# A vision tower on one core: uncentred weights for the first two tiles, and a third accumulating transfer with a new order of products in the second stage

### What is the reference?

```python
# tokens: 64 images x 36 patches of 768 values -> 37 tokens of 256
y = layernorm(patches, ln1_w, ln1_b) @ lin_w + lin_b
y = concat(cls, layernorm(y, ln2_w, ln2_b)) + pos
h = y + attention(norm(y))                 # 16 heads of 16
# feed-forward, on hn = norm(h)
q   = (hn @ Wq)  ->  2 x 4 heads x 64
sim = q . keys                             # 2 x 4 heads x 64 keys
top 8 keys of each side, top 8 of the 64 pairs of each head, softmax over them
experts = sum over picked pairs of share * silu(hn . down[pair]) * up[pair]
mlp     = silu(hn @ Wg + bg) * (hn @ Wu + bu) @ Wd + bd
out = h + mlp + experts
```

### What was edited?

In the first stage the first two tiles multiply by weights with the gain but not centred (`first_hi`, `first_lo`); the mean's part is taken off afterwards (`off` holds column sum times mean times rstd, less the bias). The column sums and the bias row come from one product with a 33-column operand and are spread over the partitions by two products of one row. Centred weights are made later, for the third tile on. The folding of the similarity weights moves behind the first tile's product, and uses both halves of the array's rows. The bias rows arrive ready in three loads instead of twelve.

In the second stage a third accumulating transfer adds the upper half of `coef` onto the lower one, `coef` has two buffers, 8 transposes a tile are left (16 in the last tile), the transposed coefficients lie in the banks of `ps_u`, pair sums are done two heads at a time, `epair` has two buffers in place of four, and the order of the work on TensorE, VectorE and ScalarE is new.

```diff
 def embed(t, j, u):
-    if not late(t, 1):
-        fold_bias()
+    add, sign = lin_bias, ALU.add
+    if not late(t, NU):                      # NU = 2
...
+        dve.scalar_tensor_tensor(off[:, :], colsum[0:C, :], mr[:, t:t + 1], lin_bias[:, :],
+                                 ALU.mult, ALU.subtract).then_inc(off_ready, 1)
+        dve.wait_ge(off_ready, t + 1)
+        add, sign = off, ALU.subtract
     dve.wait_ge(lin_ps, t + 1)
     dve.wait_ge(rstd1_ready, t + 1)
     dve.scalar_tensor_tensor(y[:, :], ps_l[0:C, 0:D], rstd[:, 0, u:u + 1], add[:, :],
                              ALU.mult, sign).then_inc(y_ready, 1)
...
 def linear(t, j, u):
...
+    w_hi, w_lo = (lin_hi, lin_lo) if late(t, NU) else (first_hi, first_lo)
     for k in range(KP):
         if not late(t, 1) and k % KG == 0:
-            pe.wait_ge(lin_lo_ready, k // KG + 1)
+            pe.wait_ge(first_lo_ready, k // KG + 1)
+        elif late(t, NU) and not late(t, NU + 1) and k % KG == 0:
+            pe.wait_ge(lin_lo_ready, k // KG + 1)
+        if not late(t, 1) and k == KG:
+            spread_rows()
...
 def pair_sums(t, half):
+    heads = slice(2 * half, 2 * half + 2)
+    if t:
+        dve.wait_ge(q["high_done" if half else "low_done"], 16 * t)
+    dve.tensor_tensor(pair[:, heads, :, :], ...)        # two heads in one instruction
...
+def add_halves(t):
+    pool.wait_ge(q["low_done"], 16 * (t + 1))
+    pool.wait_ge(q["high_done"], 16 * (t + 1))
+    pool.dma_start(coef[:, t % 2, 0, :], coef[:, t % 2, 1, :],
+                   accum_op=ALU.add).then_inc(q["full_done"], 16)
...
 def transpose_coef(t):
-    if t + 2 < 2 * NP:
-        pe.wait_ge(q["gate_ready"], t + 3)
-    for half in range(2):
+    if t + 3 < 2 * NP:
+        pe.wait_ge(q["up_ready"], t + 4)
+    last = t == NB - 1
+    if not last:
+        pe.wait_ge(q["full_done"], 16 * (t + 1))
+    for half in range(1 + last):
...
 # VectorE, second stage
 for t in range(-1, NB + 1):
-    top_keys(t) top_pairs(t) best_pairs(t) relative(t)   mlp(t + 1)
-    pair_sums(t, 0) pair_sums(t, 1) head_sums(t) pair_sums(t, 2) log_sum_exp(t) pair_sums(t, 3)
-    weights(t - 1)   split_hid(t + 1)   pick(t, 0..3) rest_of(t)   result(t - 1)   split_hfT
+    weights(t - 1)   mlp(t + 2)
+    top_keys(t + 1) top_pairs(t + 1) best_pairs(t + 1) relative(t + 1)   split_hid(t + 2)
+    pair_sums(t + 1, 0) head_sums(t + 1)   result(t - 1)   log_sum_exp(t + 1) pair_sums(t + 1, 1)
+    pick(t + 1, 0..3) rest_of(t + 1)   split_hfT   stats
 # ScalarE, second stage
-    round_hfT gates(t + 1) expert_silu(t + 1) norm_f exp_best(t) round_hid(t + 1)
-    log_sums(t) shares(t, 0..3) ups(t + 2) copy_sims(t + 1)
+    gates(t + 2) copy_sims(t + 1) expert_silu(t + 2) norm_f exp_best(t + 1) round_hid(t + 2)
+    log_sums(t + 1) shares(t + 1, 0..1) ups(t + 3) round_hfT shares(t + 1, 2..3)
 # TensorE, second stage
-    mlp_out(t - 1) experts(t + 2) transpose_coef(t - 1) ups_product(t + 2)
-    similarities(t + 1) experts_out(t - 1) transpose_pair gates_product(t + 2)
+    ups_product(t + 2) transpose_pair mlp_out(t - 1) gates_product(t + 2)
+    similarities(t + 1) transpose_coef(t - 1) experts(t + 2) experts_out(t - 1)
```

More of the change, by code:

```diff
@@ L48 @@
 EPS = 1e-5
+NU = 2
 BIG = 65536.0
@@ L117, in vit_tower @@
         mask_moved = sem("mask_moved")
-        rep_ready = sem("rep_ready")
+        rows_ps = sem("rows_ps")
+        rows_ready = sem("rows_ready")
+        spread_ps = sem("spread_ps")
+        w_bias = sem("w_bias")
         bias_ready = sem("bias_ready")
@@ L163, in vit_tower @@
             lin_f = sp_("lin_f", [128, KP, D])
-            lin_c = sp_("lin_c", [128, KP, D])
             mask_f = sp_("mask_f", [128, 2 * C + 2 * HB * C])
[L166 to L169, removed]
+            wqf = sp_("wqf", [2 * RET, PH, D])
+            keys = sp_("keys", [2 * RET, PH, NK])
+            ln1_wb = sp_("ln1_wb", [128, KP, QR + 1])
+            rows_sb = sp_("rows_sb", [QR + 1, D])
+            ones_f = sp_("ones_f", [QR + 1, 128])
+            first_hi = sp_("first_hi", [128, KP, D], F32R)
+            first_lo = sp_("first_lo", [128, KP, D], F32R)
+            colsum = sp_("colsum", [128, D])
+            off = sp_("off", [C, D])
+            mr = sp_("mr", [C, NU])
         down_hi = sb("down_hi", [128, KD, NE], F32R)
@@ L418, in vit_tower @@
             rstd1_ready = sem("rstd1_ready")
+            mr_ready = sem("mr_ready")
+            off_ready = sem("off_ready")
+            colsum_ready = sem("colsum_ready")
             rstd2_ready = sem("rstd2_ready")
@@ L463, in vit_tower @@
             loads_mask = [(mask_f[r * QR:r * QR + 4, :], I["mask"]) for r in range(NQ)]
[L464 to L471, removed]
+            loads_rows = [(ln2_w[:, :], I["ln2_w"]), (pos_add[:, :], I["ln2_b_cls"]), (pos[:, :], I["pos"])]
             loads_b = [
@@ L518, in _ @@
                 load_x(0, 0, 0)
-                load_xT(1, 0, 1)
-                load_x(1, 0, 1)
                 for dst, src in ((wqf[:, :, :], I["wqf"]), (keys[:, :, :], I["keys"])):
                     sp.dma_start(dst, src).then_inc(w_sim, 16)
+                load_xT(1, 0, 1)
+                for dst, src in loads_rows:
+                    sp.dma_start(dst, src).then_inc(w_b, 16)
+                load_x(1, 0, 1)
                 for dst, src in loads_a2:
                     sp.dma_start(dst, src).then_inc(w_a, 16)
[L525 to L530, removed]
                 load_x(2, 1, 0)
@@ L784, in body @@
                         aggregate(st2_ready, mv2, st2, mv2_ready, t2, u2)
+                    if has(2) and not has(1):
+                        split_xT(*tile_at(j, u, 3))
                     if has(0):
@@ L794, in body @@
                         tokens(*tile_at(j, u, 2))
-                    if has(3):
+                    if has(2) and not has(1):
+                        bf16_masks()
+                    if has(3) and (has(1) or not has(2)):
                         split_xT(*tile_at(j, u, 3))
+                    if has(3) and not has(2):
+                        low_linear()
                     if has(2):
@@ L800, in body @@
                         values(*tile_at(j, u, 1))
+                    if has(1) and not has(0):
+                        low_centred()
                     if has(3):
@@ L819, in body @@
                         aggregate(st1_ready, mv1, st1, mv1_ready, t3, u3)
+                    if has(3) and not has(2):
+                        fold_bias()
+                    if has(2) and not has(1):
+                        centre()
                 fold_gain()
@@ L839, in round_weights, with round_centred, copy_rows @@
                     for k in range(0, KP, KG):
+                        act.wait_ge(fold_ready, k // KG + 1)
+                        act.activation(first_hi[:, k:k + KG, :], lin_f[:, k:k + KG, :],
+                                       ACT.Copy).then_inc(first_hi_ready, 1)
+                def round_centred():
+                    for k in range(0, KP, KG):
                         act.wait_ge(centred, k // KG + 1)
-                        act.activation(lin_hi[:, k:k + KG, :], lin_c[:, k:k + KG, :],
+                        act.activation(lin_hi[:, k:k + KG, :], lin_f[:, k:k + KG, :],
                                        ACT.Copy).then_inc(lin_hi_ready, 1)
+                def copy_rows():
+                    act.wait_ge(rows_ps, 1)
+                    act.activation(rows_sb[:, :], ps_o[0:QR + 1, 0:D], ACT.Copy).then_inc(rows_ready, 1)
                 def round_wide(hi, w):
@@ L891, in body @@
                             round_weights()
+                            copy_rows()
+                        if has(2) and not has(1):
                             round_simw()
+                            round_centred()
                     if has(1):
@@ L1025, in fold_similarities @@
                     for k in range(KD):
-                        for n in range(2 * PH):
-                            i = pe.matmul(ps_s[:, k, n * NK:(n + 1) * NK], wqf[:, n, k * 128:(k + 1) * 128],
-                                          keys[:, n, :], start=True, stop=True)
+                        for n in range(PH):
+                            for e in range(2):
+                                half = slice(e * RET, (e + 1) * RET)
+                                i = pe.matmul(ps_s[:, KD * e + k, n * NK:(n + 1) * NK],
+                                              wqf[half, n, k * 128:(k + 1) * 128], keys[half, n, :],
+                                              start=True, stop=True)
                     i.then_inc(simw_ps, 1)
@@ L1165, in _ @@
                     sp.wait_ge(h1_stored[u], 16 * ((NA + 1 - u) // 2))
-                for t in range(-2, NB + 1):
-                    if 4 <= t + 6 < NB:
-                        load_h(t + 6)
+                for t in range(-3, NB + 1):
+                    if t + 7 < NB:
+                        load_h(t + 7)
                     if t >= 1:
@@ L1187, in add_heads @@
```

(180 more changed lines are left out.)

191 lines of the change are left out of this document (90 added, 101 removed).

### Where does the old version spend its time?

One profiled execution on the slowest core, in us unless ns is written; L12 is line 12 of the kernel. 1 busy time (PEld: TensorE's weight loads), 2 busy tenths in 40 slices (PEclk: granted clock), 3 DMA queues, 4 the chain that ended last, 5 costly groups with the idle time before them and its releaser, 6 DMA issues.

```text
span 660.2 us, 16531 instructions
## 1 busy us (share of the span) xinstructions
PE 624.2 (95%) x6320; PEld 565.5 (86%) x6320; DVE 555.0 (84%) x1157; ACT 386.7 (59%) x697; POOL 232.7 (35%) x431
## 2 busy tenths in 40 slices
PE   4799999999999999796999999999999999999977
PEld 3678888888888887686989999999999999999975
DVE  4476878888888888754999999999999999999994
ACT  2226353536353536527877777777777777777640
POOL 1155757565656566720222112122222221101110
PEclk9779999999999999898899999999999999999989
DMA  8472222121212111003333333444444433333430
GB/s 255 111 303 76 68 61 88 52 94 51 95 49 97 49 55 40 14 10 123 65 70 76 72 69 71 86 88 89 89 88 88 89 69 64 62 64 66 81 79 13
DMA packets 25683, 53.30 MB, mean 81 GB/s; under 512 B 3782, under 2 KB 14320, under 8 KB 24928
## 3 DMA queue, kind: packets, MB, share of 16 engines
q1 hardware_dynamic: 19744, 33.56, 15.9%
q0 software_dynamic: 5184, 18.88, 15.7%
q10 hardware_dynamic: 704, 0.19, 0.2%
HBM read 28.87 MB, written 4.85 MB: 51 GB/s over the span
## 4 chain that ended last, share of the span: by engine, by line
PE 51%; ACT 2%; DVE 1%; issue 1%; DVEq 0%; ACTq 0%
PE ps_o L1457 10%; PE ps_s L217 5%; PE ps_s L218 5%; PE ps_s L216 5%; PE ps_s L1446 5%; PE ps_yl L216 3%; PE ps_yl L218 3%; PE ps_yl L217 3%; PE ps_o L1431 3%; PE ps_o L1433 3%; PE ps_o L1432 3%; PE ps_x L259 1%; PE ps_x L260 1%; PE ps_x L261 1%; PE ps_x L248 1%
## 5 line engine op out<-in xcount | busy, mean ns | idle before, releaser
L1188 POOL DMA_DIRECT2D coef<-pair x36 | 31.8, 882 | 254.1 <-DVE pair L1252 214.3
L604 POOL TENSOR_TENSOR diag<-nident,mx 112x448 bf16<-112x448 f32 x88 | 85.0, 988 | 32.6 <-DVE mx L698 32.6
L1388 ACT ACTIVATE epair<-pair,neg_lse 128x1024 f32<-128x1024 f32 x76 | 81.2, 1141 | 17.8 <-DVE neg_lse L1231 17.8
L1239 DVE TENSOR_TENSOR pair<-sims 128x1024 f32<-128x1024 f32 x76 | 91.3, 1224 | 0.0
L1457 PE MATMUL ps_o<-up,wT 128*128 128x256 f32 x304 | 71.5, 390 | 5.0 <-DVE wT L1283 5.0
L865 ACT ACTIVATE kT<-ps_x,bk 128x112 f32<-128x112 f32 x44 | 13.2, 350 | 102.8 <-PE ps_x L1010 102.8
L1457 PEld LDWEIGHTS ps_o<-up,wT 128*128 128x128 f32 x304 | 59.4, 196 | 14.6 <-DVE wT L1283 5.5
L1341 ACT ACTIVATE gate<-ps_s,bg 128x256 f32<-128x256 f32 (+1 forms) x80 | 30.5, 469 | 53.6 <-PE ps_s L218 53.6
L698 DVE TENSOR_REDUCE mx<-ps_s 112x4 f32<-112x448 f32 x88 | 49.9, 610 | 3.3 <-PE ps_s L963 2.6
L216 PE MATMUL ps_yl<-hfT_hi,down_lo 128*128 128x256 f32 (+1 forms) x160 | 47.1, 294 | 5.4 <-ACT silu L1352 5.4
L1252 DVE SCALAR_TENSOR_TENSOR pair<-pair,best,epair 128x1024 f32<-128x1024 f32 x38 | 48.6, 1279 | 0.0
(11 more groups left out here) (153 smaller groups left out, 1946.5 us busy)
## 6 DMA issues: line engine op xcount, KB each, us to landing
coef<-pair POOLq DMA_DIRECT2D x36, 512.0 KB, 5.0
xT<-in_xT SPq DMA_DIRECT2D x22, 336.0 KB, 4.4
xin<-in_x SPq DMA_DIRECT2D x22, 336.0 KB, 4.7
hx<-h_dram SPq DMA_DIRECT2D x19, 128.0 KB, 3.8
hr<-h_dram SPq DMA_DIRECT2D x19, 128.0 KB, 3.4
h_dram<-h SPq DMA_DIRECT2D x21, 111.0 KB
out<-hr SPq DMA_DIRECT2D x18, 128.0 KB, 1.9
down<-in_down SPq DMA_DIRECT2D x1, 1024.0 KB, 7.7
```

Of the source, the lines that this page charges most:

```text
L604: pool.tensor_tensor(diag[0:C, heads, :], nident[:, :].unsqueeze(1).to_broadcast([C, HB, C]), mx[:, heads].unsqueeze(2).to_broadcast([C, H ...
L1239: dve.tensor_tensor(pair[:, n, :, :], sims[:, t % 2, 0, n, 0:XR].unsqueeze(2).to_broadcast([128, XR, NK]), sims[:, t % 2, 1, n, :].unsquee ...
L1388: act.activation(epair[:, n, :, :], pair[:, n, :, :], ACT.Exp, bias=neg_lse[:, n:n + 1]).then_inc(q["epair_ready"], 1)
```

### What were the times without the change?

| | before |
|---|---|
| median of three runs | 661.64 us (661.11 to 662.29) |
| profiled execution | 662.02 us |
| its span | 660.2 us |
| TensorE busy in the span | 624.2 us (95%) |
| VectorE busy | 555.0 us (84%) |
| ScalarE busy | 386.7 us (59%) |
| mean granted TensorE clock | 0.974 |
| accumulating transfers `coef<-pair` | 36 of 512.0 KB, 5.0 us from issue to landing |

### Faster or slower?

Change in run time: +6.9%.

The changed kernel takes 708.2 us (705.1 to 709.9, four runs) against 661.96 us before: 1.0695 times as long, with a 95% interval of 1.0659 to 1.0731.

What follows compares the result with a forecast made beforehand. The prediction took TensorE to set the second stage's pace, almost level with VectorE after the change. From 661.6 us it took 12.6 for the second stage and 5 for the start, giving 644 us, range 634 to 655.

Steps and rivals of the forecast that it cites:

- the two engines are then almost level: Second stage: TensorE at 17.75 us a tile and VectorE at 17.65 less 0.17 for the negation, so about 18.0 with small waits.
- The gain itself: Second stage: half the coefficient transposes go, 0.95 us a tile on TensorE, giving a gain of 0.7 us a tile.
- the 12.6 of my sum: Second stage: a gain of 0.7 us a tile on 18 tiles, 12.6 us in all.
- the window of 37.40 us: Second stage before the change: a two-tile window with TensorE busy throughout, VectorE for 35.30 us, read as 18.7 us a tile.
- The rival that I named: Second stage: extra transfers slow one another, TensorE waits 2.5 us a tile, losing 45 us; about 685 us, chance of slower 0.05.
- The start: First stage: on uncentred weights the first tile's product starts near 13.5 us, 7 us sooner; 5 us of gain kept.

### Why was the prediction wrong?

I forecast 644 us, between 634 and 655, with a chance of 0.93 for faster. The kernel became 46 us slower.

**The main cause.** The new order of the second stage closes a ring over three engines, and a tile (from one start of the instruction that multiplies the coefficients with the silu to the next) cannot be shorter than one turn of it: TensorE's product for the experts, ScalarE's silu of it, then on ScalarE a norm, a table load, an exponential and the rounding of the gated hidden block, then VectorE's split of that block with the pair sums and the residual sum behind it, then TensorE's next product for the output, which writes the bank that this sum empties, and behind that the next experts' product. The rounding needs nothing from the silu; it only stands behind it. With the rounding put ahead of the silu, and nothing else altered, the changed kernel takes 660.0 us instead of 708.2, and a steady tile 17.35 us instead of 20.14.

**The step that failed** is "the two engines are then almost level, so I expect small waits on each other and about 18.0 us a tile". I added up what each engine has to do in a tile and took the greater sum, with a little for waits, for the tile's time. That holds only if no chain through several engines, each in its own order, comes back to its start in the next tile later than that. In the changed kernel VectorE waited 2.1 us a tile for the rounding, TensorE 1.6 us a tile for the residual sum. The diff's new orders were enough to follow the chain: the silu waits for a product at the end of TensorE's tile, and stands ahead of the rounding.

In one turn of the ring the rounding's input was ready at 434.52 us, and the rounding started at 437.83, behind the silu, which had waited for the experts' product until 434.88. The Trainium skill says in "PSUM — Partial Sum Buffer", section "Engine vs sequencer instructions", that the queues of ScalarE, VectorE and GpSimd are strictly first in, first out. The trace agrees: though its input had been ready for 3.3 us, the rounding did not pass what stood ahead of it.

**The wait is paid twice, in part.** TensorE was idle 1.87 us a steady tile, and its busy time was 18.28 us a tile against 17.35 with the rounding put ahead, for the same products. Of these 0.93 us about 0.6 are the clock: in four of the ten tiles measured the granted clock was 0.92 and TensorE busy for 18.7 us, where 17.18 us did for as many matmuls (127) in the one such tile at the full clock. In one of the four, after a wait of 1.78 us, 15 matmuls followed each other at 0.21 us instead of 0.12. The other 0.3 us is there in tiles at the full clock too (17.18 against 16.93 us for 127 matmuls, 18.15 against 17.85 for 133), and I do not know its cause. The Trainium skill's "Perfetto Trace Analysis", section "Matmul Optimizations", says that the matmul engine scales its power with its use and that matmuls should therefore come back to back in batches. The trace agrees in part: with the rounding put ahead TensorE was busy all through eleven tiles and the clock stayed at 1.00, but in one of five like tiles of the changed kernel it stayed there too, behind a wait of 1.78 us.

**The gain itself was near the forecast, in part by luck.** I forecast 0.95 us of transposes less and, with small waits taken off, 0.7 us net a tile. With the rounding put ahead the gain is 0.69 us a tile (18.04 to 17.35). But there it has no waits to take off, and the transposes are worth less than I priced them: with the third transfer then taken out and the 8 transposes put back, a tile takes 18.13 us, 0.78 us more. That kernel takes 671.9 us, so the transfer is worth about 12 us in all, near the 12.6 of my sum. And the window of 37.40 us that I took for two tiles was not a whole number of tiles: a tile before took 18.04 us, not 18.7.

**The fill was left out.** My sum put the time up to the first multiplication of coefficients with the silu at nothing more than before, without a reason. From the start of the second stage it grew from 36.4 us to 54.7, and to 49.3 with the rounding put ahead. The 12.9 us that remain take back what the shorter tiles bring: that kernel is 11.4 us faster behind this point, and at 660.0 us it is only 0.3% faster than before (a ratio of 0.9973, 0.9946 to 0.9999). In these 49.3 us TensorE was idle for 13.3 us, against 5.1 us of 36.4 before; it waited 5.2 us for ScalarE's first bias step, 5.2 us for ScalarE's norm of a later pair and 3.2 us for a split. The new order of VectorE also multiplies a tile's coefficients only behind the picks of the next tile. The third transfer is not the cause, as the fill takes 48.9 us with the rounding ahead and the transfer taken out. That it comes from the order is read from the traces and the kernel, and not shown: no kernel with another order of the fill was run.

**The rival that I named was the wrong one.** I put the danger in the third transfer's delay. It landed in 4.6 us, the first two in 5.1 us instead of 5.0, TensorE never waited for it, and with the transfer taken out the changed kernel took 713.8 us instead of 708.2.

**The start was about right.** I kept 5 us for it; with the first stage's part alone the kernel took 656.5 us against 662.5, and the second stage began 5.7 us sooner. In the whole changed kernel it began only 2.5 us sooner, and where that difference comes from is open.

**What stays open.** I expected that moving the residual sum ahead of the pair sums would bring 18 to 33 us; the kernel took 705.3 us, 3 us less, which is within the spread of the runs. The trace shows why: TensorE's wait moved from the residual sum (0.3 us in all) to the split of the next pair's tokens (17.4 us in 12 tiles), by the waits a second way round from the same late rounding. That second way was not cut by a run of its own. With the third transfer taken out of the changed kernel I expected its tile to grow by 0.9 us, and it grew by 0.3: the 8 transposes add 0.9 us in every second tile only (18.96 to 19.89 us at the full clock), and in the other they fill a wait of 0.60 us that TensorE had there anyway. Why the clock fell in four of five like tiles, and not in the fifth, is open.

### What carries over to other kernels?

When a change reorders several engines' programs, the busy sums of a tile give only a lower bound; follow the chain from a late product through every in-order engine until it comes back to that product one tile later, and compare its length with the tile. On each engine, look for work whose input is early but which stands behind an instruction that waits for a late one; moving one such call ahead brought 48 us here. Count the fill as well: what an order adds ahead of the first finished tile is paid once, and with 19 tiles that was as much as the steady gain.

### What did the runs show of the hardware?

A wait of 1.78 us on TensorE was followed by a lower clock in four of five like tiles, at 1.5 us more of busy time in each: over ten tiles 0.6 us a tile, beside 1.87 us of idle time. Three accumulating transfers of 512 KB a tile instead of two left the median landing of each at 4.6 to 5.1 us, with a DMA share of 0.55 where the rounding stood ahead.
